# The last chunk of an attention and mixture-of-experts layer on one core: its four units as three groups (two together, two singly) instead of two groups (three and one)

## The chip, the cores and the metric

The kernel runs on one core of a Trainium2 chip. The metric is the device time of one execution in microseconds; lower is better. The engines are named as in the profile: PE (TensorE, with PEld for its weight loads), DVE (VectorE), ACT (ScalarE), POOL (GpSimd) and SP (the queue that issues DMAs).

## What is computed

One layer on two sequences of 1024 tokens of 128 features: a layer norm with a modulation, causal attention with 16 heads of 8 features that share one key and one value head, a gated residual, then a second modulated norm and a mixture of 16 experts (each token takes its 4 best, weights normed to one) beside a shared expert.

```python
h = _layernorm(x) * (1 + ca) + sa
x = x + ga * _L0_attn_ref(h, w_attn, w_proj)         # q: 16 heads x 8, k and v: one head of 8, causal softmax
h = _layernorm(x) * (1 + cb) + sb
x = x + gb * _L0_ffn_ref(h, ...)
# in _L0_ffn_ref, xf = the tokens:
g = sigmoid(xf @ gate_w.T)                           # 16 gates
topv, topi = top_k(g, 4); wn = topv / sum(topv)      # combine[token, expert] = wn, else 0
h = silu(einsum('td,edh->eth', xf, e_win)) * einsum('td,edh->eth', xf, e_vin) * combine.T[:, :, None]
routed = einsum('eth,ehd->td', h, e_wout)
shared = silu(xf @ ws_in) * (xf @ vs_in) @ ws_out
out = shared + routed
```

All is float32. The 16 experts of 64 hidden features are handled as 8 slices of 128 (two experts each); the shared expert is slice 0, so there are FC + 1 = 9 slices.

## The kernel before

Tokens are handled in 16 units of 128 tokens, four to a chunk. `order` is the order of the units; it ends with units 12, 13, 14, 15 (the names of the plan's entries carry unit or chunk numbers: chunks 0, 2, 1, 3 in this order, so chunk 3 is `LAST`).

One list, `plan`, written out by a small planner ahead of time (lines 99 to 302), sets the order of every engine: each engine walks over the same list and issues its part of each entry, so an instruction stands behind everything that its engine has to do for earlier entries, and waits there on semaphores. The planner keeps an imagined clock (`now`, advanced 0.87 for each step of the scores). `then` (line 103) appends follow-up entries with the earliest time at which they may go; `others` (line 200) emits those that are due between two steps.

The entries that matter here:

- `max` and `split_max`, `shift`: the row maxima that the softmax subtracts. PE makes a block of scores in one of three PSUM banks (`m_bank`), DVE reduces it (line 847). When a unit's maxima are complete, DVE splits them (lines 855 to 861), PE transposes them (1045), ACT copies, SP sends them into the operand `qa`. The scores of that unit wait for it. All maxima are done some 70 us before the end; the last `shift` is that of unit 15.
- `scores` and `pv`: for each of 72 blocks of 128 keys, four `scores` entries of 4 heads each (PE into one of three `s_bank`, ACT takes Exp from there, line 695), then `pv`: eight PE products (line 1130). `evac` copies the result of a unit out of PSUM (717), and `oT`, `yT`, `proj` turn and project it, with a norm's statistics at the end of `proj` (874 to 880).
- for a group of units the second half of the layer: `norm2` (POOL makes the reciprocal deviation in lines 562 and 563, DVE or POOL scales, 772 or 572), `h2` (transpose and modulation, 658), `h2_split` (the operand into two parts that PE takes in a one-pass float32 format, DVE 887 and 888 for the last groups), `route` and four `pick` steps (gates and top 4, DVE 896 to 914), `combT` and `spread` (the weights are sent through DRAM to all partitions, `comb_wide`), then for each slice f: `hin` (three PE products for x*w_in into an `s_bank`, ACT Silu, line 699), `gate` (times the weight of the token, POOL line 637, for chunk 3 DVE line 919), `vin` (three PE products for x*v_in into an `m_bank`, DVE multiplies, line 952), `down` (PE product with w_out, two passes), and at the end `gated` (ACT scales, 740) and `turn` (PE transposes, DVE adds, SP sends the rows out).
- the last unit, 15, alone (group `END`): tokens stand on the partitions, so that the weights need no spreading. `up_end` (i = 0 to 4): three PE products give w_in and v_in of two slices at once, ACT Silu (704), DVE multiplies (925). `turn_end` (i = 0 to 2): DVE multiplies by the weight of the token (933), PE transposes (1098), ACT copies (708). `down_end`: nine products, DVE scales and adds (939, 940), SP sends.

`group` (line 61) says which units are a group: chunks of four, chunk 3 with only three (384 columns wide), and `END` with one. ACT loads another table whenever it goes from Exp to Silu or back (ACT_TABLE_LOAD); Silu runs in bursts for that reason.

```python
    group = {c: (c, 4 * c, 4) for c in CHUNKS} | {LAST: (LAST, 4 * LAST, 3), END: (LAST, 4 * LAST + 3, 1)}
```

When the `h2` of the last unit is emitted, what is left of chunk 3 is written out by hand (lines 122 to 135): its remaining gates, vins and downs, then `up_end`, the picks, `down` 8, `gated`, `turn_end` and `turn`.

## Time and profile before

| | us |
|---|---|
| median of 3 runs | 408.71 |
| lowest, highest | 406.87, 410.38 |
| the profiled execution, its own time | 409.16 |
| its span (first to last instruction) | 407.4 |
| PE busy in the span | 369.8 (91%) |
| DVE busy | 273.6 (67%) |
| ACT busy | 228.3 (56%) |
| POOL busy | 91.8 (23%) |

The profiled execution's own time is 1.8 us above its span and 0.45 us above the median. All times below are from the start of the span. Line numbers are those of the kernel before; a group of rows says which engine it is.

### The profile page before, as it was taken

The numbers are of one execution on the slowest core, as the hardware profiler recorded it, in microseconds if no ns is written. First come the engines' busy times: TensorE is split into PE (matmuls) and PEld (weight loads), VectorE is DVE, ScalarE is ACT, GpSimd is POOL, SyncE is SP. The second block draws the span as 40 slices with busy tenths as digits, with TensorE's granted clock in tenths as the row PEclk, the third lists the DMA queues.
The fourth block names the chain that finished last, engine by engine and source line by source line (L and its number), as shares of the span: only waits on it lengthen the run. The fifth ranks groups of instructions, "written<-read, shape, count | busy, mean of one in ns | idle before, by whom it ended". The sixth has DMA issues, their size and how long they took to land.

```text
span 407.4 us, 6100 instructions
## 1 busy us (share of the span) xinstructions
PE 369.8 (91%) x2137; PEld 178.6 (44%) x2137; DVE 273.6 (67%) x649; ACT 228.3 (56%) x425; POOL 91.8 (23%) x123
## 2 busy tenths in 40 slices
PE   7978989899999989999889889999989999788974
PEld 7753434444463434437434333334623533234543
DVE  4699755999958988853777357998497870141553
ACT  1313576566678644446753477767865554578332
POOL 6149007304100495004250000041063000010000
PEclk9896799999999999999999999999998999899999
DMA  8540136032107100800110010000080000003200
GB/s 195 118 117 19 49 77 175 6 79 53 27 2 170 43 0 3 208 1 28 39 39 2 0 29 0 2 1 1 9 204 2 0 2 1 26 2 85 74 0 26
DMA packets 24157, 19.46 MB, mean 48 GB/s; under 512 B 7152, under 2 KB 20880, under 8 KB 24128
## 3 DMA queue, kind: packets, MB, share of 16 engines
q1 hardware_dynamic: 23712, 18.69, 18.4%
q10 hardware_dynamic: 416, 0.39, 0.3%
q8 instruction: 17, 0.28, 0.3%
q14 instruction: 12, 0.10, 0.1%
HBM read 11.22 MB, written 1.17 MB: 30 GB/s over the span
## 4 chain that ended last, share of the span: by engine, by line
PE 65%; DVE 19%; ACT 7%; issue 4%; POOL 2%; DMA 1%; POOLq 0%; DVEq 0%; ACTq 0%
PE bank L962 61%; DVE mn L847 11%; ACT pr L695 2%; DVE sl L952 2%; PE bank L1138 1%; POOL xn L572 1%; PE bank L999 1%; ACT L695 1%; DMA xs<-in_L_attn_x 1%; ACT L699 1%; DVE q_left L824 1%; PE bank L1173 1%; PE bank L1045 0%; DVE shift L860 0%; DMA qa<-shiftT 0%
## 5 line engine op out<-in xcount | busy, mean ns | idle before, releaser
L695 ACT ACTIVATE pr<-bank 128x512 f32<-128x512 f32 x288 | 161.0, 599 | 105.7 <-PE bank L962 103.9
L847 DVE TENSOR_REDUCE mn<-bank 128x1 f32<-128x512 f32 (+3 forms) x304 | 185.3, 655 | 49.6 <-PE bank L962 49.0
L962 PE MATMUL bank<-ka,qa 96*128 96x128 bf16 (+3 forms) x576 | 110.2, 283 | 9.7 <-DVE mn L847 5.6
L962 PE MATMUL bank<-qa,ka 98*128 98x512 bf16 x288 | 110.1, 394 | 3.3 <-ACT pr L695 1.5
L962 PE MATMUL bank<-pr,va 128*32 128x512 f32 x576 | 78.3, 616 | 0.0
L962 PEld LDWEIGHTS bank<-ka,qa 96*128 96x128 bf16 x576 | 47.3, 100 | 60.5 <-DVE mn L847 28.2
L962 PEld LDWEIGHTS bank<-qa,ka 98*128 98x128 bf16 x288 | 28.0, 100 | 83.8 <-ACT pr L695 41.6
L962 PE MATMUL bank<-hT_parts,up_parts 128*128 128x512 f32 (+1 forms) x216 | 60.6, 410 | 1.1 <-ACT sl L699 1.0
L562 POOL TENSOR_SCALAR rstd<-mv 128x4 f32<-128x4 f32 (+2 forms) x9 | 2.1, 234 | 186.3 <-DVE mv L880 186.1
L962 PEld LDWEIGHTS bank<-hT_parts,up_parts 128*128 128x128 f32 x216 | 38.5, 189 | 12.3 <-issue 2.2
L637 POOL TENSOR_TENSOR sl<-sl,comb_wide 128x512 f32<-128x512 f32 x24 | 29.8, 1275 | 50.8 <-ACT sl L699 29.6
L952 DVE TENSOR_TENSOR sl<-sl,bank 128x512 f32<-128x512 f32 (+1 forms) x36 | 23.4, 651 | 24.6 <-PE bank L962 22.5
L962 PE MATMUL bank<-sl,w_out 128*128 128x512 f32 (+1 forms) x72 | 35.4, 573 | 1.2 <-DVE sl L952 1.1
L699 ACT ACTIVATE sl<-bank 128x512 f32<-128x512 f32 (+1 forms) x36 | 19.8, 572 | 5.6 <-PE bank L962 4.4
L962 PEld LDWEIGHTS bank<-pr,va 128*32 128x32 f32 x576 | 11.4, 108 | 21.1 <-ACT pr L695 12.6
L717 ACT ACTIVATE osb<-bank 128x512 f32<-128x512 f32 x16 | 9.6, 599 | 17.0 <-PE bank L962 17.0
L868 DVE RECIPROCAL rec<-bank 128x16 f32<-128x16 f32 x16 | 4.0, 251 | 19.0 <-PE bank L1138 18.8
L962 PEld LDWEIGHTS bank<-sl,w_out 128*128 128x128 f32 x72 | 12.9, 190 | 6.9 <-issue 3.2
L572 POOL TENSOR_SCALAR xn<-xs,mv,rstd 128x128 f32<-128x128 f32 x20 | 15.7, 796 | 0.5
L962 PE MATMUL bank<-ident 128*128 128x128 f32 x78 | 13.6, 324 | 1.9 <-POOL ident L536 1.9
L658 ACT ACTIVATE hT<-bank,mod 128x512 f32<-128x512 f32 (+2 forms) x9 | 6.6, 730 | 14.9 <-PE bank L999 14.9
L962 PEld LDWEIGHTS bank<-ident 128*128 128x128 f32 x78 | 12.1, 232 | 2.3 <-POOL ident L536 1.9
(140 smaller groups left out, 264.1 us busy)
## 6 DMA issues: line engine op xcount, KB each, us to landing
comb_wide<-comb_rows SPq DMA_DIRECT2D x24, 256.0 KB, 5.2
qa<-q_marks SPq DMA_DIRECT2D x4, 768.0 KB, 5.4
qa<-qp SPq DMA_DIRECT2D x18, 128.0 KB
comb_wide<-comb_rows SPq DMA_DIRECT2D x8, 192.0 KB, 3.7
xs<-in_L_attn_x SPq DMA_DIRECT2D x4, 256.0 KB, 4.0
qa<-qp SPq DMA_DIRECT2D x12, 64.0 KB
out_x<-xs SPq DMA_DIRECT2D x3, 256.0 KB, 2.3
sl<-in_L_ffn_e_win SPq DMA_DIRECT2D x1, 512.0 KB, 3.8
```

Of the source, the lines that this page charges most:

```text
L572: ins = gp.tensor_scalar(xn[:, k % 2, i, :], xs[:, u, :], mv[:, u, 0:1], rstd[:, u:u + 1], ALU.subtract, ALU.mult)
L637: gp.tensor_tensor(sl[:, f, :], sl[:, f, :], comb_wide[:, f - 1, :], ALU.mult).then_inc(gated_up, 1)
L658: act.activation(to, small[at[x]][:, 0:w], ACT.Identity, scale=mod[:, j + 1, b:b + 1], bias=mod[:, j, b:b + 1]).then_inc(small_read[at[x]], 1)
L695: act.activation(pr[:, n % NPB, g, :], s_bank[in_s[x] % NS][:, :], ACT.Exp, scale=SCALE).then_inc(s_read, 1)
L699: act.activation(sl[:, f, 0:width[c]], s_bank[in_s[x] % NS][:, 0:width[c]], ACT.Silu).then_inc(s_read, 1)
L717: act.activation(osb[:, p % 2, :], o_bank[:, :], ACT.Copy).then_inc(evac_done, 1)
L824: v.scalar_tensor_tensor(k_rest[:, :], small[at["k", c]][:, :], is_one[:, :], k_hi_part[:, :], ALU.add, ALU.subtract).then_inc(small_read[ ...
L847: v.tensor_reduce(mn[:, place[u] % 2, part, h:h + n], m_bank[k % NM][:, 0:n * w].rearrange("p (n w) -> p n w", w=w), AX.X, ALU.max, negate ...
L952: v.tensor_tensor(sl[:, f, 0:w], sl[:, f, 0:w], m_bank[k % NM][:, 0:w], ALU.mult).then_inc(m_read, 1)
L962: return pe.matmul(out, lhsT, rhs, start=start, stop=stop, skip_group_check=True)
L999: ins = pe.transpose(small[at[x]][:, i * P:(i + 1) * P], xn[:, k % 2, i, :], ident[:, :])
L1138: ins = pe.transpose(small[at[x]][:, i * P:(i + 1) * P], osb[:, place[u] % 2, i * P:(i + 1) * P], ident[:, :])
```

## The change

Chunk 3 is now three groups: units 12 and 13 together (`LAST`, 256 columns), unit 14 alone and unit 15 alone (`SOLOS`, the second is `END`). Both single units are done with tokens on the partitions.

- The whole second half for units 12 and 13 no longer waits for unit 14: its `norm2`, `h2`, `h2_split`, `route` and picks stand among the last maxima, its `combT` behind the last `shift`.
- The `gate` of chunk 3 moves from DVE to POOL; its `vin` is no longer followed at once by its `down`: the downs come later, two at a time between steps of the scores.
- Unit 14 takes the path of `END`: the five `up_end` entries stand in one burst among the scores, then three `mix` (the weight, on DVE), three `turn_end` (banks `m_bank`, evacuated by DVE instead of ACT), one `down_end`. Its intermediate lies in `hT`, which is no longer needed.
- For `END`, `turn_end` is split into `mix` and `turn_end`, and the copy goes back into the same buffer. Behind the last `pv` only unit 15 is left.

The core of the diff (semaphore counts, buffers' views and the numbering left out):

```diff
-    END = NC
-    GROUPS = CHUNKS + [END]
-    group = {c: (c, 4 * c, 4) for c in CHUNKS} | {LAST: (LAST, 4 * LAST, 3), END: (LAST, 4 * LAST + 3, 1)}
+
+    SOLOS = [NC, NC + 1]
+    END = SOLOS[-1]
+    GROUPS = CHUNKS + SOLOS
+    group = {c: (c, 4 * c, 4) for c in CHUNKS} | {LAST: (LAST, 4 * LAST, 2)}
+    group |= {c: (LAST, 4 * LAST + 2 + i, 1) for i, c in enumerate(SOLOS)}
...
         elif kind == "h2" and a != END:
             side.append((now + (1.6 if turn_of[a] < 3 else 0.9), ("h2_split", a)))
             smalls.append((now + 1.6, ("route", a)))
-            st["h_ready"][turn_of[a]] = now + (5.0 if turn_of[a] < 3 else 2.5)
+            if a in SOLOS:
+                side.append((now + 3.2, ("up_end", a, 0)))
+            else:
+                st["h_ready"][turn_of[a]] = now + (5.0 if turn_of[a] < 3 else 2.5)
         elif kind == "h2":
-            plan.extend([("h2_split", a), ("route", a)])
-            for f in range(1, FC + 1):
-                for q in (side, vins):
-                    for y in [y for y in q if y[1] in (("gate", LAST, f), ("vin", LAST, f))]:
-                        q.remove(y)
-                        plan.append(y[1])
-                        if y[1][0] == "gate":
-                            vins.append((now, ("vin", LAST, f)))
-                        else:
-                            plan.append(("down", LAST, f - 1))
-            plan.extend([("up_end", 0), *(("pick", a, i) for i in range(4)), *(("up_end", i) for i in range(1, EP))])
-            plan.extend([("down", LAST, FC), ("gated", LAST), ("turn_end", 0), ("turn", LAST)])
-            plan.extend([*(("turn_end", i) for i in range(1, ET)), ("down_end",)])
+            plan.extend([("h2_split", a), ("route", a), ("up_end", a, 0), *(("pick", a, i) for i in range(4))])
+            plan.extend(("up_end", a, i) for i in range(1, EP))
+            for i in range(ET):
+                plan.extend([("mix", a, i), ("turn_end", a, i)])
+            plan.append(("down_end", a))
         elif kind == "route":
             side.append((now + 1.4, ("pick", a, 0)))
         elif kind == "pick" and x[2] < 3:
             side.append((now + 0.8, ("pick", a, x[2] + 1)))
+        elif kind == "up_end":
+            plan.extend(("up_end", a, i) for i in range(1, EP))
+        elif kind == "pick" and a in SOLOS:
+            side.extend((now + 1.8 + 0.9 * i, ("mix", a, i)) for i in range(ET))
+        elif kind == "mix":
+            side.append((now + 0.8, ("turn_end", a, x[2])))
+        elif kind == "turn_end" and x[2] == ET - 1:
+            smalls.append((now + 1.2, ("down_end", a)))
         elif kind == "pick":
             smalls.append((now + 1.4, ("combT", a)))
         elif kind == "combT":
...
-            vins.append((now + {c0: 3.5, LAST: 0.2}.get(a, 1.7), ("vin", a, x[2])))
-        elif kind == "vin" and a == LAST:
-            if x[2]:
-                plan.append(("down", LAST, x[2] - 1))
+            vins.append((now + {c0: 3.5, LAST: 1.0}.get(a, 1.7), ("vin", a, x[2])))
...
         if st["down"]:
             c, f = st["down"]
-            plan.append(("down", c, f))
-            st["down"] = (c, f + 1)
-            if f == FC:
+            n = min(FC + 1 - f, 1 if c != LAST else 2)
+            plan.extend(("down", c, f + i) for i in range(n))
+            st["down"] = (c, f + n)
+            if f + n > FC:
...
+    vector_norms = [("norm", c0), ("norm", c1), ("norm2", LAST), *(("norm2", c) for c in SOLOS)]
...
+        solo = {SOLOS[0]: hT[:, 0:3, :].rearrange("p c x -> p (c x)"), END: pr[:, 0, :, :].rearrange("p g x -> p (g x)")}
+        up_end = {c: solo[c][:, 0:(FC + 1) * P].rearrange("p (f m) -> p f m", m=P) for c in SOLOS}
+        out_end = {c: solo[c][:, (FC + 1) * P:(FC + 2) * P] for c in SOLOS}
...
-                elif kind == "gate" and x[1] != LAST:
+                elif kind == "gate":
                     c, f = x[1:]
+                    w = width[c]
                     gp.wait_ge(comb_in[c][(f - 1) // SPREAD], 16 * EC)
                     gp.wait_ge(s_read, in_s["hin", c, f] + 1)
-                    gp.tensor_tensor(sl[:, f, :], sl[:, f, :], comb_wide[:, f - 1, :], ALU.mult).then_inc(gated_up, 1)
+                    gp.tensor_tensor(sl[:, f, 0:w], sl[:, f, 0:w], comb_wide[:, f - 1, 0:w], ALU.mult).then_inc(gated_up, 1)
...
+                    if c != END:
+                        act.wait_ge(h2_parts, 3)
                     act.wait_ge(m_ready, in_m[x] + 1)
-                    act.activation(up_end[:, fs, :], end_bank(x)[:, :, 0, :], ACT.Silu).then_inc(end_silu, 1)
...
+                elif kind == "mix":
...
+                    v.wait_ge(share_ready, turn_of[c] + 1)
+                    v.wait_ge(m_read, in_m["up_end", c, (fs.stop - 1) // 2] + 1)
+                    part = up_end[c][:, fs, :].rearrange("p f (s m) -> p (f s) m", m=F)
+                    v.tensor_tensor(part, part, eg[:, units(c).start, e0:e1].unsqueeze(2).broadcast_to([P, e1 - e0, F]),
                                     ALU.mult).then_inc(end_mixed, 1)
+                elif kind == "turn_end" and x in in_m:
+                    c, i = x[1:]
+                    fs = slice(4 * i, min(4 * i + 4, FC + 1))
+                    v.wait_ge(m_ready, in_m[x] + 1)
+                    v.tensor_copy(up_end[c][:, fs, :].rearrange("p f m -> p (f m)"),
+                                  turn_bank(x)[:, 0:P * (fs.stop - fs.start)]).then_inc(m_read, 1)
```

Where the rows move. On DVE, from the `proj` of unit 13 to the last `split_max` and on. Before (L952 is `vin` of the chunk ahead, L847 a maximum, L855 to L861 the split):

```order
L952 TENSOR_TENSOR sl<-sl,bank4 128x512
L847 TENSOR_REDUCE mn<-bank5 128x1
L847 TENSOR_REDUCE mn<-bank3 128x1
L847 TENSOR_REDUCE mn<-bank4 128x1
L952 TENSOR_TENSOR sl<-sl,bank5 128x512
L847 TENSOR_REDUCE mn<-bank3 128x1
L847 TENSOR_REDUCE mn<-bank4 128x1
L952 TENSOR_TENSOR sl<-sl,bank5 128x512
L847 TENSOR_REDUCE mn<-bank3 128x1
L855 TENSOR_TENSOR mn<-mn 128x16
L860 CAST shift<-mn 128x16
L861 TENSOR_TENSOR shift<-mn,shift 128x16
```

After (L899 and L900 are the split of `h2` of units 12 and 13, L908 and L909 `pick` 0, L963 a `vin`, L859 a maximum, L867 to L873 the split of the maxima):

```order
L859 TENSOR_REDUCE mn<-bank4 128x1
L899 CAST hT_parts<-hT 128x256
L900 TENSOR_TENSOR hT_parts<-hT,hT_parts 128x256
L963 TENSOR_TENSOR sl<-sl,bank5 128x512
L859 TENSOR_REDUCE mn<-bank3 128x1
L859 TENSOR_REDUCE mn<-bank4 128x1
L908 TENSOR_SCALAR eg<-eg 128x2x16
L909 RECIPROCAL eg<-eg 128x2x16
L963 TENSOR_TENSOR sl<-sl,bank5 128x512
L859 TENSOR_REDUCE mn<-bank3 128x1
L867 TENSOR_TENSOR mn<-mn 128x16
L872 CAST shift<-mn 128x16
```

Four instructions of the new group stand in front of the last split of the maxima; two more, its norm (L784 xn x2), stand 8 rows ahead of this piece, behind the statistics of unit 13.

On POOL, the end of its work. Before (L637 is a gate of chunk 1, L562 and L563 make the reciprocal deviation):

```order
L572 TENSOR_SCALAR xn<-xs,mv,rstd 128x128 x4
L527 CAST hT_parts<-hT 128x512
L528 TENSOR_TENSOR hT_parts<-hT,hT_parts 128x512
L637 TENSOR_TENSOR sl<-sl,comb_wide 128x512 x8
L562 TENSOR_SCALAR rstd<-mv 128x3
L563 TENSOR_TENSOR rstd<-rstd,neg_half 128x3
L562 TENSOR_SCALAR rstd<-mv 128x1
L563 TENSOR_TENSOR rstd<-rstd,neg_half 128x1
```

After (L646 is a gate, L570 and L571 the deviation):

```order
L646 TENSOR_TENSOR sl<-sl,comb_wide 128x512 x5
L570 TENSOR_SCALAR rstd<-mv 128x2
L571 TENSOR_TENSOR rstd<-rstd,neg_half 128x2
L646 TENSOR_TENSOR sl<-sl,comb_wide 128x512 x3
L646 TENSOR_TENSOR sl<-sl,comb_wide 128x256 x5
L570 TENSOR_SCALAR rstd<-mv 128x1
L571 TENSOR_TENSOR rstd<-rstd,neg_half 128x1
L646 TENSOR_TENSOR sl<-sl,comb_wide 128x256 x3
L570 TENSOR_SCALAR rstd<-mv 128x1
L571 TENSOR_TENSOR rstd<-rstd,neg_half 128x1
```

The norm of units 12 and 13 now stands between gates 5 and 6 of chunk 1, and eight gates of chunk 3, half as wide, are new on POOL.

On PE, from the last step of the scores. Before (w_out is a `down`, hT_parts,up_parts a `vin`, ident,osb the `oT` of unit 15):

```order
L962 MATMUL bank6<-pr,va 32x512 x4
L962 MATMUL bank2<-qa,ka 128x512
L962 MATMUL bank3<-hT_parts,up_parts 128x384 x3
L962 MATMUL bank7<-sl,w_out 128x384
L962 MATMUL bank6<-pr,va 32x512 x4
L962 MATMUL bank4<-hT_parts,up_parts 128x384 x3
L962 MATMUL bank7<-sl,w_out 128x384
L1138 MATMUL bank6<-ident,osb 128x128 x4
L962 MATMUL bank5<-hT_parts,up_parts 128x384 x3
L962 MATMUL bank7<-sl,w_out 128x384
L1145 MATMUL bank6<-ident,y 128x128
L962 MATMUL bank3<-hT_parts,up_parts 128x384 x3
```

After, from the burst of `up_end` of unit 14 (up_parts,hT_parts) among the scores (qa,ka):

```order
L973 MATMUL bank1<-qa,ka 128x512
L973 MATMUL bank5<-up_parts,hT_parts 128x512 x3
L973 MATMUL bank3<-up_parts,hT_parts 128x512 x3
L973 MATMUL bank4<-up_parts,hT_parts 128x512 x3
L973 MATMUL bank5<-up_parts,hT_parts 128x512 x3
L973 MATMUL bank3<-up_parts,hT_parts 128x256 x3
L973 MATMUL bank2<-qa,ka 128x512
L973 MATMUL bank4<-hT_parts,up_parts 128x256 x3
L973 MATMUL bank0<-qa,ka 128x512
L973 MATMUL bank6<-pr,va 32x512 x4
L973 MATMUL bank1<-qa,ka 128x512
L973 MATMUL bank5<-hT_parts,up_parts 128x256 x3
```

After, at the end:

```order
L973 MATMUL bank0<-qa,ka 128x512
L973 MATMUL bank1<-qa,ka 128x512
L973 MATMUL bank6<-pr,va 32x512 x4
L973 MATMUL bank2<-qa,ka 128x512
L973 MATMUL bank6<-pr,va 32x512 x4
L1158 MATMUL bank6<-ident,osb 128x128 x4
L1165 MATMUL bank6<-ident,y 128x128
L973 MATMUL bank6<-w_projg,yT 128x128
```

All vins and downs of chunk 3 and the whole of unit 14 now stand in front of the last `pv`; behind it `oT`, `yT` and `proj` of unit 15 have nothing between them.

## Rows read from the trace of the kernel before

**Rows 1.** The page, 40 equal slices (10.2 us each).

```profile
PE   7978989899999989999889889999989999788974
```

**Rows 2.** Windows: stretch, length, busy of PE, PEld, DVE, ACT, POOL (instructions), clock, DMA share, GB/s.

```profile
323.90:334.00 10.10, 9.76 (x56) 4.13 (x54) 9.11 (x18) 4.91 (x9) 0.00 (x0) 1.00 0.01 2
334.00:382.50 48.50, 42.69 (x210) 18.47 (x210) 9.78 (x35) 31.14 (x59) 1.12 (x2) 0.96 0.14 39
382.50:407.40 24.90, 17.27 (x87) 12.29 (x87) 12.54 (x39) 6.46 (x14) 0.81 (x2) 1.00 0.04 11
```

**Rows 3.** Timeline of PE around and behind the last `pv`: start, length, instructions [idle before].

```profile
381.41 1.06 PE L962 MATMUL bank<-pr,va 128*32 128x512 f32 x8
382.41 0.79 PE L962 MATMUL bank<-hT_parts,up_parts 128*128 128x384 f32 x3
383.04 0.81 PE L962 MATMUL bank<-sl,w_out 128*128 128x384 f32 x2
383.68 0.60 PE L1138 MATMUL bank<-ident,osb 128*128 128x128 f32 x4
...
388.04 0.39 PE L962 MATMUL bank<-w_projg,yT 128*128 128x128 f32 x2
...
391.99 0.27 PE L999 MATMUL bank<-ident,xn 128*128 128x128 f32 x1
```

**Rows 4.** Timeline of DVE behind the last `pv`.

```profile
390.38 0.35 DVE L772 TENSOR_SCALAR xn<-xs,mv,rstd 128x128 f32<-128x128 f32 x1 [1.09 <-POOL rstd L563]
...
399.07 0.55 DVE L933 TENSOR_TENSOR pr<-pr,eg 128x384 f32<-128x384 f32 x1
400.69 0.56 DVE L956 TENSOR_TENSOR xs<-bank,xs 128x384 f32<-128x384 f32 x1 [1.08 <-PE bank L1173]
401.17 0.88 DVE L933 TENSOR_TENSOR pr<-pr,eg 128x512 f32<-128x512 f32 x2
```

**Rows 5.** Timeline of PE: `up_end`, transposes and `down_end` of unit 15.

```profile
393.46 3.33 PE L962 MATMUL bank<-up_parts,hT_parts 128*128 128x512 f32 x12
...
401.91 0.77 PE L1098 MATMUL bank<-ident,pr 128*128 128x128 f32 x5 [1.25 <-DVE pr L933]
402.51 2.17 PE L962 MATMUL bank<-w_out,pr 128*128 128x128 f32 x18
```

**Rows 6.** Timeline of DVE: norm, split and first picks of chunk 3 (three units).

```profile
358.89 0.86 DVE L772 TENSOR_SCALAR xn<-xs,mv,rstd 128x128 f32<-128x128 f32 x3 [1.41 <-POOL rstd L563]
361.15 0.36 DVE L887 CAST hT_parts<-hT 128x384 fp32r<-128x384 f32 x1 [1.40 <-ACT hT L658]
361.55 0.56 DVE L888 TENSOR_TENSOR hT_parts<-hT,hT_parts 128x384 fp32r<-128x384 f32 x1
362.93 0.19 DVE L896 TENSOR_SCALAR eg<-eg 128x48 f32<-128x48 f32 x1 [0.82 <-ACT eg L728]
363.15 0.45 DVE L897 RECIPROCAL eg<-eg 128x48 f32<-128x48 f32 x1
363.64 0.33 DVE L901 MAX8 top<-eg 128x8 f32<-128x16 f32 x3
...
364.67 0.15 DVE L909 TENSOR_REDUCE tsum<-top 128x3 f32<-128x12 f32 x1
```

**Rows 7.** Timelines of POOL and DVE: one small cast during gates and without them.

```profile
298.83 9.84 POOL L637 TENSOR_TENSOR sl<-sl,comb_wide 128x512 f32<-128x512 f32 x8 [21.23 <-DMA comb_wide<-comb_rows]
...
301.39 1.19 DVE L860 CAST shift<-mn 128x16 bf16<-128x16 f32 x1
...
333.71 0.17 DVE L860 CAST shift<-mn 128x16 bf16<-128x16 f32 x1
```

**Rows 8.** Timeline of ACT: the table load ahead of the Silus of chunk 3.

```profile
364.87 1.28 ACT L699 ACT_TABLE_LOAD   x1
366.17 1.26 ACT L699 ACTIVATE sl<-bank 128x384 f32<-128x384 f32 x3
```

**Rows 9.** Timeline of PE: the longest wait between 334 and 382.5 us.

```profile
350.26 1.09 PE L1138 MATMUL bank<-ident,osb 128*128 128x128 f32 x4 [1.82 <-ACT fT L740]
```

More of the change, by code:

```diff
@@ L95, in adaln_attention_moe_kernel @@
     LEAD = 9
-    SPACE = {"shift": 1.3, "oT": 1.7, "yT": 1.2, "proj": 1.4, "h2": 1.6, "route": 1.3, "combT": 1.3, "turn": 1.5, "gates": 1.3,
+    SPACE = {"shift": 1.3, "oT": 1.7, "yT": 1.2, "proj": 1.4, "h2": 1.6, "route": 1.3, "combT": 1.3, "turn": 1.5, "gates": 1.3, "down_end": 0.5,
              "hT": 1.6, "q": 2.6, "k": 2.6, "v": 1.2, "gated": 0.0}
-    RANK = ("shift", "gates", "proj", "yT", "oT", "hT", "q", "k", "v", "h2", "route", "combT", "turn", "down")
+    RANK = ("shift", "gates", "proj", "yT", "oT", "hT", "q", "k", "v", "h2", "route", "combT", "turn", "down_end", "down")
     plan = []
@@ L309, in adaln_attention_moe_kernel @@
     at, use, uses = {}, {}, [0] * 2
-    late = [("oT", order[-1]), ("yT", order[-1]), ("proj", order[-1]), ("h2", END), ("route", END), ("down_end",)]
+    late = [("oT", order[-1]), ("yT", order[-1]), ("proj", order[-1]), ("h2", END), ("route", END), ("down_end", END)]
     for n, x in enumerate(plan):
@@ L318, in adaln_attention_moe_kernel @@
             early_uses = uses[1]
-    in_s = {x: n for n, x in enumerate(x for x in plan if x[0] in ("scores", "hin", "turn_end"))}
-    in_m = {x: n for n, x in enumerate(x for x in plan if x[0] in ("max", "vin", "up_end"))}
-    gate_no = {x: n for n, x in enumerate(x for x in plan if x[0] == "gate" and x[1] != LAST)}
+    in_s = {x: n for n, x in enumerate(x for x in plan if x[0] in ("scores", "hin") or x[:2] == ("turn_end", END))}
+    in_m = {x: n for n, x in enumerate(x for x in plan if x[0] in ("max", "vin", "up_end", "turn_end") and x not in in_s)}
+    gate_no = {x: n for n, x in enumerate(x for x in plan if x[0] == "gate")}
     norms = [x for x in plan if x[0] in ("norm", "norm2")]
+    vector_norms = [("norm", c0), ("norm", c1), ("norm2", LAST), *(("norm2", c) for c in SOLOS)]
     norm_no = {x: n for n, x in enumerate(norms)}
@@ L509, in _ @@
                 elif kind in ("turn", "down_end"):
-                    c = x[1] if kind == "turn" else END
+                    c = x[1]
                     ov = out_d.rearrange("b (t p) d -> p (b t) d", p=P)
@@ L564, in _ @@
                     k = norm_no[x]
-                    if x not in (("norm", c0), ("norm", c1), ("norm2", LAST), ("norm2", END)):
+                    if x not in vector_norms:
                         gp.wait_ge(rstd_ready, k + 1)
@@ L914, in _ @@
                                         tsum[:, 1, 0:n].unsqueeze(2).broadcast_to([P, n, E]), ALU.mult).then_inc(share_ready, 1)
-                elif kind == "gate" and x[1] == LAST:
-                    c, f = x[1:]
-                    v.wait_ge(comb_in[c][(f - 1) // SPREAD], 16 * EC)
-                    v.wait_ge(s_read, in_s["hin", c, f] + 1)
-                    v.tensor_tensor(sl[:, f, 0:width[c]], sl[:, f, 0:width[c]], comb_wide[:, f - 1, 0:width[c]], ALU.mult
-                                    ).then_inc(gated_last, 1)
@@ L935, in _ @@
                 elif kind == "down_end":
-                    u = units(END).start
+                    c = x[1]
+                    u = units(c).start
                     v.wait_ge(small_ready[at[x]], use[x] + 1)
                     v.wait_ge(gb_ready, 1)
-                    own(v.tensor_tensor(out_end, small[at[x]][:, 0:D], gb_wide[:, :], ALU.mult))
-                    v.tensor_tensor(xs[:, u, :], xs[:, u, :], out_end, ALU.add).then_inc(small_read[at[x]], 1)
+                    own(v.tensor_tensor(out_end[c], small[at[x]][:, 0:D], gb_wide[:, :], ALU.mult))
@@ L1103, in _ @@
                         if f % 4 == 0:
-                            pe.wait_ge(s_read, in_s["turn_end", f // 4] + 1)
-                        ins = mm(small[at[x]][:, 0:D], down_end[:, f, :], w_out[:, f, :], start=f == 0, stop=f == FC)
+                            t = ("turn_end", c, f // 4)
+                            if t in in_s:
+                                pe.wait_ge(s_read, in_s[t] + 1)
+                            else:
+                                pe.wait_ge(m_read, in_m[t] + 1)
+                        ins = mm(small[at[x]][:, 0:D], up_end[c][:, f, :], w_out[:, f, :], start=f == 0, stop=f == FC)
                     ins.then_inc(small_ready[at[x]], 1)
```

60 lines of the change are left out of this document (30 added, 30 removed).

## The prediction

> **What bounds the kernel now.** I read the page's slices first, then the busy time by stretch, then the timelines of the engines through the last 85 us. The slices of PE [rows 1] are mostly eights and nines up to slice 34 and then 7, 8, 8, 9, 7, 4: PE is nearly always at work until the scores end, and the last part has the larger holes. The stretches [rows 2] say what holds each part. From 323.9 to 334 us, where the last maxima are made, PE is busy for 9.76 of 10.10 us and DVE for 9.11: both are full, and each waits for the other's banks. From 334 to 382.5 us (the scores and pvs of the last ten blocks) PE is busy for 42.69 of 48.5 us, so it leaves 5.8 us, while ACT is busy for 31.14 and DVE for 9.78. Behind the last pv, from 382.5 to 407.4 us, PE is busy for 17.27 of 24.9 us, but this stretch is a chain of dependent steps of unit 15, with the remains of chunk 3 in between.
>
> So the question is a trade: work leaves a stretch with holes (the last 24.9 us) and enters stretches in which PE has few. It pays where the chain at the end gets shorter by more than the earlier stretches get longer.
>
> **The end: what is saved.** The last pv ends at 382.47 us [rows 3]. The `oT` of unit 15 starts 1.2 us behind it. ACT needs about 0.6 us for the copy before it; the other 0.5 us are a vin and a down that stand in between on PE. Its `proj` (w_projg) starts at 388.04 us. DVE, the transposition of y and ACT's copy before it need some 2.2 us from the end of `oT` at 384.28, my estimate from small instructions of 0.27 to 0.39 us each with the gaps between them, so it could start at 385.9: 2.1 us more. The `h2` of unit 15 starts at 391.99 us, though its xn was ready at 390.73 [rows 4]: 1.2 us more, again a vin and a down ahead of it. Further back the second weighting (L933, 401.17 us) stands behind the addition of chunk 3 (L956), which waited 1.08 us for PE; it could follow the first one at 399.62. That is 1.5 us. Together 0.5 + 2.1 + 1.2 + 1.5 = 5.3 us, between 4.5 and 6. The Silus of unit 15, their table load and the picks stand as before.
>
> **334 to 382.5 us: what enters.** All costs are PE's, as distances from one instruction to the next. Three products of 384 columns take 383.04 - 382.41 = 0.63 us, a down of two passes 383.68 - 383.04 = 0.64 us [rows 3]. The trace has neither at 256 columns; I take two thirds, 0.42 and 0.43 us, and the bounds are 0.35 and 0.55.
> - The nine `hin` get narrower: 9 x (0.42 - 0.63) = -1.9 us.
> - Before, three of nine `vin` and two of nine `down` stood ahead of the last pv; now all do: 9 x 0.42 - 3 x 0.63 = +1.9 us, and 9 x 0.43 - 2 x 0.64 = +2.6 us.
> - Unit 14 alone, by the prices of unit 15 [rows 5]: `up_end` 3.33 us for twelve products and 0.4 us for three of half the width, nine transposes at 0.77 / 5 = 0.15 us each, 1.4 us, and `down_end` 2.2 us. Together 7.3 us.
> - The `turn` of two units, about 0.3 us. The `h2` and `route` of units 12 and 13 leave this stretch for the one before, about -0.8 us.
>
> The sum is -1.9 + 1.9 + 2.6 + 7.3 + 0.3 - 0.8 = +9.4 us of PE, against which stand its 5.8 us of holes. Can they be filled? The longest, 1.82 us [rows 9], is PE at the `oT` of unit 14, behind ACT's fT: the new order keeps it, with two more scores ahead of it, about 1.4 us. New waits come in. The `route` of unit 14 needs ACT's hT, which stands behind a reload of the Exp table and one Exp: about 1.0 us. The fourth product of `up_end` needs the bank of the first, which waits for the load of Silu's table, one Silu and DVE: 0.4 us. The `down_end` of unit 14 uses the one small bank and waits until ACT has read the down of chunk 3, queued behind two Exps: 1.2 us. The last pv has no vin or down in front of it any more to cover the last Exp: 0.6 us. That is 4.6 us, so the holes shrink by 1.2 us only. The bounds: down to 1.5 us of holes (a change of -4.3), or up to 9 us (+3).
>
> The move of the gates to POOL costs nothing here that I can see: by half of 9.84 / 8 [rows 7] eight take about 5 us beside 48 us. DVE has its vins wait for them, and the proj of unit 14 is queued behind the first two vins and its norm behind a third; PE has the other hins and vins to do meanwhile, and no product waits for that norm before the hins are over.
>
> **323.9 to 334 us: what enters.** DVE gets, before the last split of the maxima, the norm of two units (2 x 0.86 / 3 = 0.6 us), its wait for POOL's deviation (1.41 us in [rows 6]; one maximum of 0.66 us stands in between now, so 0.8), the split (two thirds of 0.36 + 0.56, 0.6 us) and pick 0 (0.19 + two thirds of 0.45, 0.5 us). That is 2.5 us. PE stands at the last shift and at its banks for as long, since it does nothing out of order.
>
> A further cost comes from the neighbour. While POOL multiplies by the gates, a cast of 16 elements on DVE takes 1.19 us, and 0.17 us without it [rows 7]: the small operation sits until the running gate is over. In the new order on POOL the deviation is followed at once by gate 6, so the two xn operations of DVE start beside gates 6 and 7. I take 2 x (1.19 - 0.17) = 2.0 us; the lower bound is nothing, as the trace has no xn beside a gate. The Trainium skill agrees on the cause (GPSIMD Engine Reference, Key points): GpSimd shares its SBUF interfaces with VectorE, in contention with instructions in a 2-port mode or with two SBUF inputs.
>
> DVE has 1.0 us of holes in this stretch [rows 2], of which I let 0.7 be used up: 2.5 + 2.0 - 0.7 = +3.8 us, between 1.5 and 4.5. Behind the shift PE now meets `combT` after two scores, and this needs picks 1 to 3 of DVE, about 1.6 us (for three units picks 1 and 2 took from 363.64 to 364.82 [rows 6]): +0.8 us of waiting, between 0 and 1.6.
>
> **The sum.** 3.8 + 0.8 + 9.4 - 1.2 - 5.3 = +7.5 us. The profiled execution took 409.16 us, so it would take 416.7; that execution lies 0.45 us above the median of 408.71, so I forecast 416.2 us. A difference of 1% (4.1 us) is about what a measurement of this kernel can tell from no change.
>
> **The Silu burst.** Two table loads are new. One takes 1.28 us, from 364.87 to 366.15, and the first Silu starts at 366.17 [rows 8]. ACT gets 2 x 1.28 + 5 x 0.35 = 4.3 us, and PE has 3.7 us of `up_end`, a pv and three scores to do meanwhile, so I count only the 0.4 us above. The Trainium skill (ScalarE: Activation LUTs, What ACT_TABLE_LOAD costs) has 1.28 us and besides a drain of 1.38 us for every switch, 2.66 us in all. By its figure the two switches would cost ACT another 2.8 us. The row shows no such gap.
>
> **The rivals.**
> 1. The moved work fills PE's holes: the trade the other way. It decides where PE stands at fewer than 1.5 us of holes between 334 and 382.5, because downs taken two at a time and the gates on POOL let it run on. With the small ends of the other terms: 1.5 + 0 + 9.4 - 4.3 - 6 = +0.6 us, and with the 18 triples and 9 downs at their lower bound of 0.35 (27 x 0.07 = 1.9 us less) -1.3 us: 407.4 to 409.3 us, not slower. For it: ACT and DVE have room. Against it: each new wait above is a dependence that no neighbour covers. Chance 0.22, its own range 404 to 412.
> 2. The two xn are not held up by the gates: 2.0 us less, 414.2 us. For it: DVE's second xn follows the first with no wait between them. Against it: all three small operations beside gates at 301 us were held. Chance 0.17.
> 3. ACT becomes the bound in the burst: PE runs out of banks (three for scores, three for the rest) while ACT reloads twice, and the cover of 3.7 us falls away: +3 us, 419.2 us. Against it: ACT is busy for only 64% of that stretch. Chance 0.13.
> 4. My forecast, chance 0.48.
>
> The range from 408.5 to 421 us leaves out half of the first rival and the far end of the third. Faster by over 1% needs more than the first rival gives: 0.05. Within 1%: most of the first rival and the near edge of the others, 0.25. Slower: 0.70.
>
> **What would show it.** In the new profile: the last shift's transpose at 337 to 338 us instead of 334.15; xn of units 12 and 13 at about 0.8 us or more each; the end of the last pv near 395 us instead of 382.5, with PE busy for over 50 us from the shift on and 4 to 5 us of holes; then a stretch of 19 to 20 us to the end instead of 24.9. I am wrong if the last pv ends before 389 us (then the holes were filled or the products are cheaper), or if the end stretch stays above 22 us.

## The result, and the profile after

| | kernel before | changed kernel |
|---|---|---|
| median | 408.98 us (4 runs) | 420.58 us (4 runs, 418.7 to 421.13) |
| ratio of after to before | | 1.0264, interval 1.0214 to 1.0315 |
| the profiled execution: own time, span | 409.16, 407.4 | 421.13, 419.1 |

The changed kernel is slower by 2.6%, some 11.6 us. I had forecast 416.2 us, 7.5 us more; the median lies 0.4 us below the upper end of my range, 421 us. The interval is the range that holds the true ratio with 95%.

The same stretches of the changed kernel as in [rows 2], cut at its own landmarks: from the maxima behind unit 13's statistics to the last shift's transpose, from there to the end of the last pv, and the rest (length, busy of PE, PEld, DVE, ACT, POOL, clock, DMA share, GB/s):

```profile
325.50:341.20 15.70, 11.97 (x63) 5.32 (x61) 12.90 (x25) 6.41 (x12) 4.64 (x5) 0.89 0.00 1
341.20:398.80 57.60, 49.05 (x278) 26.11 (x278) 14.66 (x53) 34.55 (x65) 6.36 (x10) 1.00 0.09 27
398.80:419.10 20.30, 11.01 (x53) 8.22 (x52) 7.26 (x28) 5.98 (x13) 0.79 (x2) 0.83 0.02 4
```

The middle stretch was 48.3 us before (334.15 to 382.47) and is 57.6 us now. The last was 24.9 and is 20.3. For the first I use one more landmark, the start of the pv of block 58, which is ahead of everything the change moves on PE, DVE and ACT: from there to the shift's transpose it was 11.5 us and is 16.9. So the parts are +5.4, +9.3 and -4.6, together +10.1 us. The other 1.6 us of the profiled difference lie ahead of this landmark (322.65 before, 324.25 now; called 1.5 us below). There PE, DVE and ACT have the same instructions in both kernels; on POOL the gates 6 to 8 of chunk 1 lie ahead of it before, and behind it now.

The first part, in the timeline of DVE of the changed kernel, and under it POOL and PE:

```profile
325.42 0.66 DVE L859 TENSOR_REDUCE mn<-bank 128x1 f32<-128x512 f32 x1
326.75 2.43 DVE L784 TENSOR_SCALAR xn<-xs,mv,rstd 128x128 f32<-128x128 f32 x2 [0.67 <-POOL rstd L571]
329.10 0.67 DVE L963 TENSOR_TENSOR sl<-sl,bank 128x512 f32<-128x512 f32 x1
```

```profile
325.91 0.73 POOL L571 TENSOR_TENSOR rstd<-rstd,neg_half 128x2 f32<-128x2 f32 x1
326.61 3.71 POOL L646 TENSOR_TENSOR sl<-sl,comb_wide 128x512 f32<-128x512 f32 x3
```

```profile
326.60 0.38 PE L973 MATMUL bank<-qa,ka 98*128 98x512 bf16 x1
329.83 0.39 PE L973 MATMUL bank<-ka,qa 96*128 96x384 bf16 x2 [2.84 <-DVE sl L963]
...
341.18 0.23 PE L1056 MATMUL bank<-identb,shift 128*32 128x128 bf16 x1 [0.89 <-DVE shift L873]
...
342.69 0.39 PE L1186 MATMUL bank<-ident,eg 128*16 128x128 f32 x2 [0.75 <-DVE eg L925]
```

Two operations that take 0.86 us for three units in [rows 6] take 2.43 us for two, beside the first two (6 and 7) of POOL's three gates, which begin at 326.61 us and take 1.24 us each. PE stands for 2.84 us behind them. From 330.7 to 334.1 us PE was then granted half its clock (1.2 instead of 2.4 GHz), so its products took longer as well.

The middle stretch, in PE's list of waits (for whom, us in total, times, longest) and its costs:

```profile
PE bank L1010 <- DVE xs L967: 2.1, 1, 2.1
PE bank L1158 <- ACT fT L752: 1.6, 1, 1.6
PE bank L973 <- DVE hT L931: 1.1, 1, 1.1
PE bank L973 <- ACT fT L752: 1.1, 1, 1.1
PE bank L973 <- ACT pr L704: 0.9, 2, 0.7
```

```profile
363.45 2.04 PE L973 MATMUL bank<-hT_parts,up_parts 128*128 128x256 f32 x15
365.32 0.60 PE L1193 MATMUL bank<-ident,fT 128*128 128x128 f32 x4
...
380.03 1.03 PE L973 MATMUL bank<-sl,w_out 128*128 128x256 f32 x4
380.89 0.38 PE L973 MATMUL bank<-qa,ka 98*128 98x512 bf16 x1
...
389.64 2.27 PE L973 MATMUL bank<-w_out,hT 128*128 128x128 f32 x18 [1.05 <-ACT fT L752]
```

Three products of 256 columns take (365.32 - 363.45) / 5 = 0.37 us, a down (380.89 - 380.03) / 2 = 0.43 us. The stretch has 8.55 us of holes (57.60 - 49.05).

The end, in PE's timeline:

```profile
399.52 0.66 PE L1158 MATMUL bank<-ident,osb 128*128 128x128 f32 x4 [0.72 <-ACT osb L729]
400.95 0.30 PE L1165 MATMUL bank<-ident,y 128*128 128x128 f32 x1 [0.77 <-DVE y L884]
401.70 0.46 PE L973 MATMUL bank<-w_projg,yT 128*128 128x128 f32 x2 [0.46 <-ACT yT L736]
404.50 0.48 PE L1010 MATMUL bank<-ident,xn 128*128 128x128 f32 x1 [2.34 <-DVE xn L784]
405.68 0.58 PE L973 MATMUL bank<-gateT,hT 128*128 128x16 f32 x2 [0.70 <-ACT hT L667]
406.18 4.41 PE L973 MATMUL bank<-up_parts,hT_parts 128*128 128x512 f32 x12
```

As against [rows 3], `oT` to `proj` now takes 2.2 us (399.52 to 401.70) where it took 4.4, and `h2` follows 2.8 us behind `proj` instead of 4.0. What remains of it is the chain itself, and PE idles in every link. From 402.4 to 409.2 us it has half the clock, and the twelve products of `up_end` take 4.41 us instead of 3.33 [rows 5].

### The profile page after: what moved, and what is told of

Its sections match the earlier page's. It is cut to its first block, busy times and chain, and to the rows that moved or that the text cites. A ratio compares the mean times of both kernels' runs of the same rounds, so it can differ in the third digit from the quotient of the medians.

```text
span 419.1 us, 6240 instructions
## 1 busy us (share of the span) xinstructions
PE 372.2 (89%) x2177; PEld 183.1 (44%) x2177; DVE 278.0 (66%) x663; ACT 232.7 (56%) x434; POOL 98.2 (23%) x133
## 4 chain that ended last, share of the span: by engine, by line
PE 62%; DVE 21%; ACT 7%; issue 5%; POOL 4%; DMA 0%; POOLq 0%; DVEq 0%; ACTq 0%
PE bank L973 58%; DVE mn L859 11%; ACT pr L704 2%; DVE sl L963 2%; POOL xn L580 1%; PE bank L1158 1%; DVE xn L784 1%; POOL rstd L571 1%; ACT L704 1%; PE bank L1010 1%; PE bank L1113 1%; ACT sl L708 1%; ACT fT L752 1%; DVE q_left L836 1%; DVE y L884 0%
## 5 line engine op out<-in xcount | busy, mean ns | idle before, releaser
L859 DVE TENSOR_REDUCE mn<-bank 128x1 f32<-128x512 f32 (+3 forms) x304 | 185.1, 654 | 51.5 <-PE bank L973 51.1
L973 PE MATMUL bank<-pr,va 128*32 128x512 f32 x576 | 79.2, 623 | 0.7 <-ACT pr L704 0.7
L973 PE MATMUL bank<-hT_parts,up_parts 128*128 128x512 f32 (+1 forms) x216 | 57.2, 397 | 0.7 <-ACT sl L708 0.6
L646 POOL TENSOR_TENSOR sl<-sl,comb_wide 128x512 f32<-128x512 f32 (+1 forms) x32 | 35.5, 1137 | 83.1 <-ACT sl L708 62.3
L973 PEld LDWEIGHTS bank<-hT_parts,up_parts 128*128 128x128 f32 x216 | 36.8, 190 | 10.2 <-DVE mn L859 2.0
L570 POOL TENSOR_SCALAR rstd<-mv 128x4 f32<-128x4 f32 (+2 forms) x10 | 2.3, 230 | 162.2 <-DVE mv L892 162.0
L963 DVE TENSOR_TENSOR sl<-sl,bank 128x512 f32<-128x512 f32 (+1 forms) x36 | 22.2, 616 | 24.5 <-PE bank L973 17.9
L973 PE MATMUL bank<-sl,w_out 128*128 128x512 f32 (+1 forms) x72 | 32.5, 542 | 0.0
L708 ACT ACTIVATE sl<-bank 128x512 f32<-128x512 f32 (+1 forms) x36 | 18.9, 546 | 6.1 <-PE bank L973 5.0
L973 PEld LDWEIGHTS bank<-pr,va 128*32 128x32 f32 x576 | 11.5, 109 | 20.9 <-ACT pr L704 11.8
```

The source lines that it names most:

```text
L646: gp.tensor_tensor(sl[:, f, 0:w], sl[:, f, 0:w], comb_wide[:, f - 1, 0:w], ALU.mult).then_inc(gated_up, 1)
L708: act.activation(sl[:, f, 0:width[c]], s_bank[in_s[x] % NS][:, 0:width[c]], ACT.Silu).then_inc(s_read, 1)
L859: v.tensor_reduce(mn[:, place[u] % 2, part, h:h + n], m_bank[k % NM][:, 0:n * w].rearrange("p (n w) -> p n w", w=w), AX.X, ALU.max, negate ...
L963: v.tensor_tensor(sl[:, f, 0:w], sl[:, f, 0:w], m_bank[k % NM][:, 0:w], ALU.mult).then_inc(m_read, 1)
L973: return pe.matmul(out, lhsT, rhs, start=start, stop=stop, skip_group_check=True)
```

## The experiments

Each is an edit of the changed kernel unless it says otherwise. "First", "middle" and "end" are the three stretches above, read from each kernel's profile (changed kernel: 16.9, 57.6, 20.3; before: 11.5, 48.3, 24.9). A ratio is to the kernel before, run on the same chip; in brackets stands its 95% interval. That kernel's median was 411.21 us on the chip of gates_first, norm_behind_shift, rest_behind_pv and exp_for_silu, 408.99 us on that of both_moves, down_end_twice, clock_kept and before_reordered_end, and 408.21 us on that of the other four, so ratios are compared and not medians. What is given in us "by the ratios" is the difference of two ratios times 409 us. The ratio of the changed kernel is 1.0264 (1.0214 to 1.0315).

**gates_first**

```diff
-            for x in plan:                      # POOL
+            pool_plan = [x for x in plan if x != ("norm2", LAST)]
+            pool_plan.insert(pool_plan.index(("gate", CHUNKS[-2], FC)) + 1, ("norm2", LAST))
+            for x in pool_plan:
```

> The changed kernel with one thing moved: on POOL the norm of units 12 and 13 stands behind all eight gates of chunk 1 instead of between gates 5 and 6. Theory (the gates hold up small DVE operations): the two xn take some 0.35 us each instead of 2.43 us together, gates 6 to 8 are over by 310 us, PE's wait of 2.84 us at 329.8 shrinks to about 1 us and the half clock from 330.7 to 334.1 goes away, so 2 to 3.5 us less than the changed kernel, 417 to 418.5 us. Rival (DVE is full in this stretch anyway and the two xn only shift a wait): less than 1 us.

Ratio 1.0176 (1.0097 to 1.0256), median 417.68 us. The line of DVE that was 2.43 us is now:

```profile
324.34 0.60 DVE L786 TENSOR_SCALAR xn<-xs,mv,rstd 128x128 f32<-128x128 f32 x2 [0.67 <-POOL rstd L573]
```

The first stretch is 13.6 us instead of 16.9. So the gates cost 3.3 us there: 1.8 us of holding (2.43 - 0.60), and the other 1.5 us fit the half clock of 3.4 us behind PE's wait, which is gone here while the wait is 1.0 us. The other profiles agree: in the seven in which this wait is 2.83 to 2.85 us the stretch has a mean clock of 0.90, in the seven in which it is 0.18 or 1.02 us a mean clock of 1.00. What is left above the kernel before, 2.1 us, is plain work in a full stretch. The theory holds for the stretch. The middle was 60.6 us in this profile, 3.0 us more than in the changed kernel, with two stretches of 3.4 us at half clock (from 338 and from 365 us) where the changed kernel had none; and the end took 21.1 us instead of 20.3, with the half clock from 399 to 409 us; so of the 3.3 us this one execution kept little. By the ratios the move gave 0.9%, 3.6 us, with intervals that overlap; the stretch, not the ratio, carries the verdict.

**norm_behind_shift**

```diff
+    rebuild(...)   # behind the last shift: norm2 3; scores 62,3: h2 3; 63,0: h2_split 3, route 3;
+                   # 63,1 and 63,2: the picks; 64,0: combT 3, spread 3; then downs of chunk 1 by twos
```

> The changed kernel with norm, h2, split, route, picks and combT of units 12 and 13 moved behind the last shift, and the nine downs of chunk 1 two at a time behind them. Theory (this group costs 5.5 us where it stands, because DVE and PE are both full among the last maxima): the last shift's transpose comes at about 335.5 us instead of 341.2, PE and DVE have room afterwards, and 3.5 to 5.5 us of it remain: 415 to 417 us. Rival (the same work costs PE as much in the stretch of the scores): within 1.5 us of the changed kernel.

Ratio 1.0151 (1.0082 to 1.0219), median 416.48 us: by the ratios 1.1%, 4.6 us less than the changed kernel (1.0264). The first stretch is 11.5 us, to the tenth that of the kernel before. So all 5.4 us of it are this group's, and none the rest of the change's. The middle is 60.7 us, 3.1 more, of which one new stretch of half clock (from 364 us) takes a part, and the end 21.1 us, 0.8 more. What the group costs in the middle with the clock at full speed is seen in both_moves below.

**rest_behind_pv**

```diff
+    rebuild(...)   # ... pv 71, evac 15, down 6, down 7, oT 15, down 8, yT 15, gated 3, proj 15,
+                   # norm2 5, down_end 4, h2 5, turn 3, ...
```

> The changed kernel with the last three downs of chunk 3, its scaling, the down_end of unit 14 and the turn of two units moved behind the last pv, into the waits of unit 15's chain. That is 1.3 + 2.2 + 0.3 us of PE and two waits of 1.05 and 0.37 us that leave the scores. Theory (PE bounds the stretch of the scores, and has holes behind it): the last pv ends 4.5 to 5.2 us earlier, the stretch behind it grows by less than 1 us: 415.5 to 416.5 us. Rival (the scores are bound by ACT's Exp, or unit 15's chain is delayed by as much): within 1.5 us of the changed kernel.

Ratio 1.0139 (1.0069 to 1.021), median 415.0 us: by the ratios 5.1 us less, though the two intervals still touch. The middle is 52.7 us, 5.0 less, and the end 20.1 us, 0.2 less, though it has 3.8 us more work: in this profile the end keeps its full clock until 410.8 us. The theory holds. PE's timeline shows the work in the waits:

```profile
394.76 0.46 PE L988 MATMUL bank<-w_projg,yT 128*128 128x128 f32 x2 [0.46 <-ACT yT L751]
395.06 2.25 PE L988 MATMUL bank<-w_out,hT 128*128 128x128 f32 x18
397.56 0.33 PE L1025 MATMUL bank<-ident,xn 128*128 128x128 f32 x1 [0.25 <-DVE xn L799]
```

**exp_for_silu**

```diff
-                    act.activation(up_end[c][:, fs, :], end_bank(x)[:, :, 0, :], ACT.Silu)
+                    act.activation(up_end[c][:, fs, :], end_bank(x)[:, :, 0, :], ACT.Silu if c == END else ACT.Exp)
```

> The changed kernel with Exp in the place of Silu for unit 14 alone (another function, so the mixture's result for this unit is another): the two table loads among the scores are gone, 2.56 us of ACT. Theory (PE covers them): the wait of 1.07 us at the fourth product of up_end goes, so about 1 us less, 419.5 us. Rival (the burst of Silus makes ACT the bound): 2.5 to 3 us less, 417.5 to 418 us.

Ratio 1.0202 (1.0139 to 1.0265), median 418.0 us. By the ratios that is 2.5 us less, at the edge of the rival's 2.5 to 3 us, but the interval still holds the changed kernel's ratio, so the profile has to decide. In the profile the wait of 1.1 us at the fourth product is gone from PE's list, every other wait is as it was, and the middle is 1.5 us shorter, with full clock in both. So in these profiles the two table loads cost about 1.5 us, not the 0.4 us that I had counted; a cost of 2.5 us is not excluded by the times.

**both_moves** (norm_behind_shift and rest_behind_pv together)

> The two moves together: the norm of units 12 and 13 with what follows behind the last shift, and the last downs, the scaling, the down_end of unit 14 and the turn behind the last pv. Theory (each took its cost from another stretch): the gains of 4.6 and 5.1 us that their ratios gave add up, about 1.3% more than the faster one: a ratio to the kernel before of 1.003 to 1.006. Rival (both only free PE to wait for the same thing): no better than the second alone, 1.014.

Ratio 1.0056 (1.0016 to 1.0097), median 411.86 us: first 11.5 us, end 20.4 us, and a middle of 54.3 us. By the ratios 8.5 us less than the changed kernel, where the two moves alone gave 4.6 and 5.1: the gains nearly add up. The middle has its full clock in this profile and in that of rest_behind_pv, and is 1.6 us longer here (54.3 against 52.7). So the norm group costs 5.4 us among the last maxima and some 1.6 us behind them.

**down_end_twice**

```diff
-                    for f in range(FC + 1):
+                    for f in [*range(FC + 1)] * (1 if c == END else 2):
```

> The changed kernel with the eighteen products of unit 14's down_end issued twice (the second time gives the same result): 2.1 to 2.2 us of PE more among the scores, nothing else. Theory (PE bounds that stretch): the last pv ends 1.8 to 2.2 us later, a ratio of about 1.031. Rival (the scores wait for ACT there, and PE's work is hidden): less than 0.5 us.

Ratio 1.0339 (1.0247 to 1.0431). The products take 4.29 us instead of 2.27, and the middle 59.6 us instead of 57.6:

```profile
387.74 4.29 PE L973 MATMUL bank<-w_out,hT 128*128 128x128 f32 x36 [1.05 <-ACT fT L752]
```

Two microseconds of PE cost two: at this place of the middle stretch nothing hides PE's work.

**clock_kept**

```diff
+    for mark_at, n in (("evac", 15), 3), (("oT", 15), 3), (("yT", 15), 2), (("norm2", END), 9), (("h2", END), 3):
+        plan.insert(plan.index(mark_at) + 1, ("warm", n))
```

> The changed kernel with twenty products of 128 columns that nobody reads in PE's waits behind the last pv (behind the copy, oT, yT, norm and h2 of unit 15). Theory (the half clock from 402.4 to 409.2 us is PE's own idleness behind the last pv, and costs the products of up_end 4.41 us instead of 3.33): no half clock there, and the stretch from the last pv to the end takes 19.2 us instead of 20.3. Rival (the clock falls anyway, or the extra products delay the chain as much): 20 us or more.

Ratio 1.0267 (1.0187 to 1.0347), no gain: the rival was right. The half clock did not vanish, it moved and became shorter:

```profile
406.67 3.32 PE L976 MATMUL bank<-up_parts,hT_parts 128*128 128x512 f32 x12
411.13 0.59 PE L976 MATMUL bank<-up_parts,hT_parts 128*128 128x256 f32 x3 [1.14 <-DVE pr L934]
412.88 1.93 PE L1116 MATMUL bank<-ident,pr 128*128 128x128 f32 x9 [1.16 <-DVE pr L942]
414.60 3.22 PE L976 MATMUL bank<-w_out,pr 128*128 128x128 f32 x18
```

The same in the changed kernel:

```profile
410.93 0.59 PE L973 MATMUL bank<-up_parts,hT_parts 128*128 128x256 f32 x3 [0.34 <-DVE pr L931]
414.11 2.25 PE L973 MATMUL bank<-w_out,pr 128*128 128x128 f32 x18
```

`up_end` has its 3.3 us again, but its last three products now wait 1.14 us for DVE instead of 0.34. Behind the two waits of 1.1 us, where nothing was put, the transposes (1.93 us) and the last products (3.22 us instead of 2.25) are at half clock. From the start of `up_end` to that of `down_end` it is 7.93 us in both kernels (414.60 - 406.67 and 414.11 - 406.18). So the 1.1 us that `up_end` lost to the half clock were no loss of the same size for the end. The end took 21.1 us, 0.8 more than in the changed kernel, and the last products alone are 0.97 us longer.

**gates_on_vector**

```diff
-                elif kind == "gate":                      # POOL
+                elif kind == "gate" and x[1] != LAST:
+                elif kind == "gate" and x[1] == LAST:     # DVE, each gate just ahead of its vin in the plan
```

> The changed kernel with the eight gates of chunk 3 on DVE again, each in front of its vin. In the changed kernel PE waited 2.06 us at the h2 of unit 14 for the small bank: DVE adds chunk 1 there behind the norm of unit 14, and this norm stood on POOL behind gate 5 and on DVE beside gate 6. Theory (the gates on POOL brought that wait, which I had priced at nothing): the wait falls below 0.7 us and the last pv ends 1.3 to 2 us earlier, a ratio of about 1.022. Rival (the DVE queue gets the eight gates instead and the wait stays, or another takes its place): within 0.7 us of the changed kernel, 1.025 to 1.028.

Ratio 1.0258 (1.0215 to 1.03). PE's wait at `h2` fell from 2.06 to 1.4 us, and the middle by 0.6 us to 57.0. That is within the rival's bound of 0.7 us: most of this wait stays whoever makes the gates. It is a wait for DVE's addition, which frees the one small bank.

```profile
PE bank L1020 <- DVE xs L977: 1.4, 1, 1.4
```

**all_moves** (both_moves and gates_on_vector)

> The changed kernel with the norm group behind the last shift, the rest behind the last pv and the gates of chunk 3 on DVE: the grouping in two, one and one with all its placing costs undone that are known so far. Theory (the grouping itself has more work for PE, some 3 us, and the costs of placing are the rest): a ratio of 0.999 to 1.003 to the kernel before, so no gain over it. Rival (the grouping gains once well placed): below 0.99.

Ratio 1.003 (0.9998 to 1.0063): no gain over the kernel before, as the theory said.

**before_reordered_end** and **reordered_again** (the kernel before, its end in another order)

```diff
 pv 71, evac 15,
-gate 4, vin 3, down 2, oT 15, gate 5, vin 4, down 3, gate 6, gate 7, yT 15, vin 5, down 4, gate 8, vin 6,
-down 5, proj 15, norm2 4, vin 7, down 6, vin 8, down 7, h2 4, h2_split 4, route 4, up_end 0, picks,
-up_end 1 to 4, down 8, gated 3, turn_end 0, turn 3, turn_end 1, turn_end 2, down_end
+gate 4, vin 3, oT 15, gate 5, down 2, yT 15, gate 6, down 3, proj 15, vin 4, gate 7, norm2 4, vin 5,
+down 4, vin 6, h2 4, down 5, h2_split 4, route 4, gate 8, vin 7, pick 0, up_end 0, pick 1, vin 8, pick 2,
+pick 3, up_end 1, down 6, up_end 2, up_end 3, down 7, up_end 4, down 8, gated 3, turn_end 0 to 2,
+turn 3, down_end
```

> The kernel before, its groups as they were (three units and one), with only the list behind the last pv in another order: oT, yT, proj and h2 of unit 15 stand ahead of the vins and downs that do not hold them up, one or two of these in each of their waits, and the three weightings of unit 15 ahead of the addition of chunk 3. Theory (of the 24.9 us behind the last pv some 5 were PE's queue in front of unit 15, and this can be had without moving work in front of the last pv): 3 to 4.5 us less than the kernel before, a ratio of 0.990 to 0.993. Rival (PE and DVE have too much to do in this stretch, the end moves by less than 1 us): 0.998 to 1.0.

> The kernel before with its end in the other order, once more and in more rounds: 0.987 to 0.990 if the gain of 4.2 us behind the last pv is real, 0.995 or more if it was a good draw.

Ratios 0.9873 (0.98 to 0.9945) and 0.9893 (0.9843 to 0.9944), medians 404.41 and 404.09 us: 1.3% and 1.1% faster than the kernel before, with both intervals below 1. The end takes 20.7 us in both profiles instead of 24.9, with first and middle as before (11.5 and 48.3 to 48.5 us). PE's timeline beside [rows 3]:

```profile
383.21 0.79 PE L978 MATMUL bank<-hT_parts,up_parts 128*128 128x384 f32 x3
384.00 0.66 PE L1154 MATMUL bank<-ident,osb 128*128 128x128 f32 x4
384.49 0.81 PE L978 MATMUL bank<-sl,w_out 128*128 128x384 f32 x2
385.42 0.30 PE L1161 MATMUL bank<-ident,y 128*128 128x128 f32 x1
385.56 0.81 PE L978 MATMUL bank<-sl,w_out 128*128 128x384 f32 x2
386.21 0.43 PE L978 MATMUL bank<-w_projg,yT 128*128 128x128 f32 x2
```

`proj` stands 2.2 us behind `oT` (before: 4.4), as in the changed kernel, and vins and downs fill its waits instead of delaying it.

**changed_again** (the changed kernel, unaltered)

> The changed kernel once more, on the same chip as the others. The theory by stretches (5.4 + 9.3 - 4.6 us from the last maxima to the end, and 1.5 us further up that are not its doing) gives 10 us and a ratio of 1.025 with the last maxima beginning at 321.5 to 325 us in the profile, by chance. Rival (the 1.5 us ahead of the last maxima belong to the change): 11.5 us or more, 1.028.

Ratio 1.0277 (1.0236 to 1.0318), median 420.48 us in 6 runs. In its profile (span 418.0 us) the pv of block 58 starts at 321.7 us, earlier than before's 322.7, so the 1.5 us ahead of the landmark are not the change's. But the first stretch is 16.8, the middle 59.2 and the end 20.4 us, together 11.5 us above before: the middle now has 3.4 us at half clock (from 368 us) and is 1.5 us longer for it. Half-clock stretches of this length come and go between executions of one program: the first profile of the changed kernel also has one from 306.8 us that this one lacks. The rival's number was reached, by another cause than it named.

## Why the prediction was right, and where its size was off

It forecast slower, and the sign came from the right trade: work moved in front of the last pv costs its full time (down_end_twice: 2.0 us for 2.0; rest_behind_pv: 5.0 us for 3.8 us of work and 1.4 us of waits), while the chain behind it can only give back what stood in its way. The three stretches, in its own terms:

| term | forecast | measured |
|---|---|---|
| DVE's plain work among the maxima | 2.5 - 0.7 = +1.8 | +2.1 (gates_first against before) |
| xn held by the gates | +2.0 | +3.3 (changed kernel against gates_first) |
| waiting at combT | +0.8 | 0.75 us, within the middle |
| PE's work in the middle | +9.4 | +6.4 (PE busy 49.05 against 42.69) |
| PE's holes in the middle | -1.2 | +2.8 (8.55 against 5.8), with the 0.75 us above |
| the end | -5.3 | -4.6 |
| sum | +7.5 | +10.1, from unrounded stretches |

Of the signs that I had named, the last shift's transpose came at 341.18 us instead of 337 to 338, the last pv ended at 398.80 instead of near 395, PE was busy for 49.05 us instead of over 50, and its holes were 8.55 us instead of 4 to 5. The two xn and the end stretch came near what I had named (2.43 us for at least 1.6, 20.3 for 19 to 20).

**The first stretch** was 1.6 us too cheap. The mechanism was the one named: 2.43 us beside gates, 0.60 without. The Trainium skill's rule (GPSIMD Engine Reference, Key points), that GpSimd and VectorE contend for shared SBUF interfaces, agrees with this. It names DVE instructions in a 2-port mode or with two SBUF inputs; the trace does not show in which mode the xn ran. The holding itself cost 1.8 us, near the 2.0 forecast. The step that was too small is the cost of the holding for PE: the prediction had not counted the half clock behind the wait of 2.84 us that the holding caused, some 1.5 us.

**The middle** came to 9.3 us against 9.4 + 0.8 - 1.2 = 9.0, but by errors that cancel, and that is luck. The step "I take two thirds, 0.42" was too dear: 0.37 us. Nine transposes were priced at 0.15 us each, and the first four took 0.44 us together. The busy time of before's stretch was also inflated by a stretch of 3.4 us at half clock, an estimated 1.7 us at most (mean clock 0.96, against 1.00 after), which stood in [rows 2] and which I did not use. The middle of changed_again has such a stretch too, and there PE is busy for 50.66 us: 8.0 us more than before, as against the 9.4 forecast, and the stretch is 10.8 us longer. Against that stands the step "the holes shrink by 1.2 us". Of the five waits that I listed, three came as priced (1.6 for 1.4, 1.05 for 1.2, 0.7 for 0.6), and one was 1.1 us instead of 0.4. The one at `route` did not come; a longer one stood in front of its place: 2.06 us at `h2`, which needs the small bank that DVE had not yet freed. I had written that the gates on POOL cost nothing because "no product waits for that norm before the hins are over". But `h2` came due while that norm was still to be made, and gates_on_vector shows that POOL's gates had 0.7 us of it; the rest is DVE's queue.

**The Silu burst** was priced at 0.4 us; without its table loads the kernel's middle is 1.5 us shorter. The rival that ACT becomes the bound had 3 us more than my forecast; the profile shows 1.1 more (1.5 - 0.4). The Trainium skill (ScalarE: Activation LUTs, What ACT_TABLE_LOAD costs) has a drain of 1.38 us beside each load, that is, time in which ACT would stand besides the load itself; the loads in the new trace show none either:

```profile
372.01 1.25 ACT L704 ACTIVATE pr<-bank 128x512 f32<-128x512 f32 x2 [0.82 <-PE bank L973]
373.35 1.28 ACT L715 ACT_TABLE_LOAD   x1
374.64 0.94 ACT L715 ACTIVATE hT<-bank 128x256 f32<-128x256 f32 x3
```

**The end** gave 4.6 us where 5.3 were forecast. The links to `oT`, `proj` and `h2` shortened as worked out, by 0.5, 2.2 and 1.15 us. From the start of `up_end` to that of `down_end` it is 7.93 us instead of 9.05: 1.1 us of the 1.5 that I had put on the weighting. How much of the missing 0.7 us is the half clock from 402.4 to 409.2 us stays open: with `up_end` at full clock this distance was 7.93 us again in clock_kept, whose transposes were at half clock, and 7.26 us (399.56 to 406.82) in rest_behind_pv, where all of it was at full clock and `up_end` started later behind its operand.

**The rivals.** The first (holes filled) is refuted: there are more holes, not fewer. The second (no holding) is refuted by gates_first. The third (ACT becomes the bound) has about a third of its price in the profiles; the times of exp_for_silu leave room for more.

**What is open.** The medians differ by 11.6 us and the stretches by 10.1 in one pair of profiles and 11.5 in the other. That the 1.5 us between them are a half-clock stretch in the middle fits changed_again, but when the clock falls in a given execution was not settled. norm_behind_shift got back only part of its 5.4 us: both_moves puts 1.6 us of that down to the group's cost in the middle, and the half clock in the middle and at the end of its profile was not taken apart.
